# A joint weight product moved among the last scores of the first group, two fewer scores ahead of the attention loop, and the turn of the maxima put behind the value products

## The chip, the cores and the metric

One Trainium2 chip, eight cores, one program on all of them with no exchange between cores: each core computes 256 of the 2 x 1024 output rows. The metric is the device time in microseconds (us) of the slowest core. TensorE, VectorE, ScalarE and GpSimd are called PE, DVE, ACT and POOL in the profile's rows; SP issues most of the transfers, and PEld is TensorE's load of the stationary operand.

## The reference

Two blocks of a diffusion transformer on x (2, 1024, 256) with 16 heads of 16 channels. Cut to what the change touches:

```python
x = x_q + (cross_attention(ada_ln(x_q), ada_ln(ctx)) @ Wp + bp)      # block 0
xn = ada_ln(x)                                                       # block 1
x = x + (self_attention(xn) @ sa_ow + sa_ob)
q = x @ ca_qw + ca_qb                                                # query of the second cross attention
x = x + (cross_attention(q, ctx) @ ca_ow + ca_ob)
x = x + (gelu(ada_ln(x) @ ffn_w1 + b1) @ ffn_w2 + b2)
```

The self attention needs keys of all 1024 rows and queries of the core's own 256. The query of the second cross attention is linear in the self attention's output, so the kernel multiplies the output weight `sa_ow` by the query weight `ca_qw` beforehand: this is the joint product Wo Wq.

## The kernel before, in words

**Two passes of scores.** The softmax subtracts the row maximum, and the second pass takes the scores the other way round (keys on the partitions), where the maximum can't be formed. So the 16 heads go in four groups (g = 0 to 3), and each group needs 16 *score products* (`sa_scores`, line 720; 128 queries of a head by 512 keys, in one PSUM bank), from each of which DVE takes the maxima (`sa_maximum`, line 1172). After the 16th, DVE joins the two halves of the keys (`sa_join_maxima`, line 1178, both operands in SBUF), TensorE turns the 8 columns of maxima into rows (`sa_turn_maxima`, line 727), DVE takes them out (line 1185), and SP copies them as one more row onto the queries `qm` of the group (line 337, semaphore `sa_max_in`). Only then can the group's second pass start.

**The loop.** There are 32 steps, 8 to a group (kb = 0 to 7). A step makes two *weight products* (`sa_weights`, line 734), which ACT turns into exponentials, and some score products for later groups (`step_units`: two a step, three in the steps of `CAUGHT_UP`). Each odd step from step 3 makes two steps' *value products* (`sa_attend`, line 744, 16 small matmuls in all). Below, S is a score product, W a weight product (always a pair), A the value products of two steps, T the turn of the maxima, J one of the four joint products (two passes of 256 columns, line 816), and K a filling matmul that nobody reads (`keep_clock`, line 592). CV stands for the context's value product (line 494), which follows the first T. S13 is the score product number 13, counted from 0; W(8) is the pair of step 8. A double step is an even step and the odd one behind it.

**What sets the order.** Each engine's queue is written by hand. Score products, turns and outputs are numbered as jobs and rotate over three PSUM banks (`JOBS`, `next_job`): a job can start when the job three before it has been taken by DVE. `EARLY` is the number of score products made ahead of the loop (22), and `JOIN_MAX` and `TURN_MAX` are the steps of a group (kb) in which the next group's maxima are joined (3) and turned (5).

**Beside it.** POOL loads the two weights of the feed-forward part as soon as the first two groups' rows of maxima have landed. When the last score product (S63) is done it copies the second of them to half of the split (line 455), a pass over 128 x 2048 elements of SBUF.

Of the kernel before, what the change touches and what calls it, by code (L numbers as in the profile page):

```python
# [12 lines left out]
P = 128  # L13
CORES = 8
NB, L, D = 2, 1024, 256
# [9 lines left out]
DB = D // P  # L25
# [11 lines left out]
NG = H // HG  # L37
UNITS = HG * OB
J_BANKS, T_BANKS, PV_BANK = (2, 3, 1), (4, 5, 6, 7), 0
JOIN_MAX, TURN_MAX, TURN_OUT = 3, 5, 7  # L40
EARLY_TURN = 25
ROWS_TURN = 22
QUERY_STEPS = (28, 30)
# [26 lines left out]
def build(nc, t, out):  # L70
    with ExitStack() as ctx:
# [32 lines left out]
        w_ca = sb("w_ca", [4, DB, D])  # L104
# [33 lines left out]
        w_soT = w_p0[:]  # L138
# [22 lines left out]
        ps = ctx.enter_context(nc.psum_tensor("ps", [P, 8, CH], F32))  # L161

        def bank(c, k):
# [4 lines left out]
        kv0_in, wq_in, wp_in, own_in, ffn_in = sem("kv0_in"), sem("wq_in"), sem("wp_in"), sem("own_in"), sem("ffn_in")  # L168
# [21 lines left out]
        k_full, k_high, k_low, v_full, v_taken, v_ready = (  # L190
            sems("k_full"), sems("k_high"), sems("k_low"), sems("v_full"), sems("v_taken"), sem("v_ready"))
# [9 lines left out]
        joint_full, joint_ready, cq_full, cq_high, cq_low = (  # L201
            sem("joint_full"), sem("joint_ready"), sem("cq_full"), sem("cq_high"), sem("cq_low"))
# [31 lines left out]
        FIRST = UNIT.index((0, 1, UNITS - 1)) + 1  # L234

        EARLIEST = 3
        EARLY = FIRST + 6
        CAUGHT_UP = (2, 3)
        ALL_UNITS = NG * NC * UNITS

        def step_units(t):
# [24 lines left out]
        JOINT_BANK = SA_VALUE_BANKS[1][0]  # L266
# [201 lines left out]
        def _(pe):  # L468
# [14 lines left out]
            def context_keys(a):  # L483
                for o in range(DB):
                    for d in range(DB):
                        w = w_kv0[:, d, o * P:(o + 1) * P] if a == 0 else w_ca[:, 1, d, o * P:(o + 1) * P]
                        last = nc.tensor.matmul(ps[:, CTX_KEY_BANK[a], o * LK:(o + 1) * LK], w, ctxT[:, a, d, 0, :],
                                                start=(d == 0), stop=(d == DB - 1))
                last.then_inc(ctx_k_full, 1)
# [99 lines left out]
            def keep_clock(n, k):  # L589

                for _ in range(n):
                    nc.tensor.matmul(ps[:, k, :], pick[0:MAX_ROW, 0, :], ka[0:MAX_ROW, 0, 0:CH], start=True, stop=True)
# [120 lines left out]
            def sa_scores(u):  # L713
                g, h, n = UNIT[u]
                hp, s, i = n // (2 * OB), n // OB % 2, n % OB
                if n == 0:
                    pe.wait_ge(ka_in[h][g], 16 * 2 * len(MOVED))
                    pe.wait_ge(qm_in[g], 16 * len(MET))
                next_job(("scores", u))
                nc.tensor.matmul(job_bank(("scores", u)), qm[0:MAX_ROW, g, hp, s, i * P:(i + 1) * P],  # L720
                                 ka[0:MAX_ROW, 2 * g + s, h * CH:(h + 1) * CH], start=True,
                                 stop=True).then_inc(sa_job_full, 1)

            def sa_turn_maxima(g):
                next_job(("maxima", g))
                pe.wait_ge(sa_max_joined, g + 1)
                nc.tensor.transpose(job_bank(("maxima", g))[0:UNITS, 0:P], negmax_g[:, g % 2, :],
                                    ident).then_inc(sa_job_full, 1)
# [9 lines left out]
            def sa_attend(step):  # L738
                g, kb = step // TB, step % TB
                pe.wait_ge(sa_exp_done, (step + 1) * 2)  # L740
                if kb == 0 and g > 0:
                    pe.wait_ge(sa_pv_taken, g)
                for j in range(HG):
                    last = nc.tensor.matmul(ps[32 * j:32 * j + 32, PV_BANK, 0:OWN],  # L744
                                            v_grp[:, kb, g * HG + j, :], sa_probs[:, step % 4, j, :],
                                            start=(kb == 0), stop=(kb == TB - 1))
                last.then_inc(sa_pv_done, 1)
# [34 lines left out]
            u = 0  # L782
# [17 lines left out]
                    u += 1  # L800
            pe.wait_ge(k_low[1], DB)
            context_keys(1)
            while u <= FIRST:
                sa_scores(u)
                keep_clock(1, T_BANKS[3])
                u += 1
            sa_turn_maxima(0)
            pe.wait_ge(v_taken[0], 2)
            context_values(1)
            pe.wait_ge(wp_in, 16 * 2)  # L810
            pe.wait_ge(v_taken[1], 1)
            for u in range(FIRST + 1, EARLY):
                sa_scores(u)
                n = u - FIRST - 1
                if n < DB * DB:
                    last = nc.tensor.matmul(ps[:, JOINT_BANK, n // DB * D:(n // DB + 1) * D],
                                            w_soT[:, n % DB, n // DB * P:(n // DB + 1) * P], w_ca[:, 0, n % DB, :],
                                            start=(n % DB == 0), stop=(n % DB == DB - 1))
                    if n == DB * DB - 1:
                        last.then_inc(joint_full, 1)  # L820
                else:
                    keep_clock(1, T_BANKS[3])
            pe.wait_ge(joint_ready, 1)
            keep_clock(1, T_BANKS[3])
            pe.wait_ge(ktx_step, 4)
# [4 lines left out]
            for g in range(NG):  # L830
                pe.wait_ge(sa_max_in[g % 2], 16 * (g // 2 + 1))
                for kb in range(TB):
                    step = g * TB + kb
                    for s in range(2):
                        sa_weights(g, kb, s)
                    for u in step_units(step):
                        sa_scores(u)
                    if step == LAG + 1:
                        pe.wait_ge(v_ready, TB)
                    if kb == TURN_MAX and g + 1 < NG:  # L840
                        sa_turn_maxima(g + 1)
                    if step > LAG and step % ATTENDED == ATTENDED - 1:
                        for earlier in range(step - LAG - 1, step - LAG - 1 + ATTENDED):
                            sa_attend(earlier)
                    if step == ROWS_TURN:
                        sa_turn_rows()
                    if kb == TURN_OUT and g > 0:
                        sa_turn_out(g - 1)
                    if step == EARLY_TURN:
                        pe.wait_ge(sa_job_taken, JOB["out", 1] + 1)  # L850
                        for i in range(OB):
                            last = nc.tensor.transpose(ps[:, TURNED_BANK, i * P:(i + 1) * P], attn[:, i, 0:P], ident)
                        last.then_inc(aT_full, 1)
                    if step in QUERY_STEPS:
                        pe.wait_ge(aT_ready, 1)
                        pe.wait_ge(sa_job_taken, JOB["rows", 0] + 1)
                        query_early(0, QUERY_STEPS.index(step))
# [677 lines left out]
```

## Time and profile before

| | |
|---|---|
| median of 3 runs | 185.68 us (185.54 to 186.56) |
| the profiled execution's own time | 185.42 us |
| its span, slowest core (core 3) | 183.6 us |
| spans of the eight cores | 181.4 to 183.6 us |
| busy: PE, DVE, ACT, POOL | 171.4, 110.0, 85.2, 41.3 us |

The span runs from the first to the last instruction of the core; 1.8 us lie around it. In the rows of a timeline the columns are: start in us, busy us, engine, line, operation, out<-in, shape, number of instructions merged, and in brackets the idle time before them with what ended it. Instructions of TensorE overlap, so the distance of two starts is the better measure of what one costs.

### The profile page before, as it was taken

What the parts mean: (1) busy time and instruction counts of PE and PEld (TensorE: products, weight loads), DVE (VectorE), ACT (ScalarE), POOL (GpSimd) and SP (SyncE); (2) the same over time, 40 slices, a digit from 0 to 9 for tenths busy, and PEclk for the clock granted to TensorE, in tenths of its full rate; (3) what the DMA queues carried; (4) which work ended last, traced back from release to release, by engine and by line L of the source; (5) the groups of instructions that cost most, each with busy time, mean ns of one, the idle gap of its engine ahead of it and who ended that gap; (6) DMA issues with size and microseconds to landing.
All of it is one profiled execution on the core that took longest, in us unless ns stands there. A gap on an engine that the chain in (4) does not pass through costs nothing.

```text
span 183.6 us, 3102 instructions; the slowest of 8 cores (181.4 to 183.6 us)
## 1 busy us (share of the span) xinstructions
PE 171.4 (93%) x1189; PEld 117.1 (64%) x1189; DVE 110.0 (60%) x256; ACT 85.2 (46%) x177; POOL 41.3 (22%) x53
## 2 busy tenths in 40 slices
PE   6598989999899999999989999999999999999994
PEld 2154466666686685658866455655556577778993
DVE  3634996355343747757987978789720028293680
ACT  5014594703443335424306466665779732701820
POOL 2220669400000202006696001000420072005000
PEclk9958999999999999999999999999999999999999
DMA  6999768795000000597947507200000000000001
GB/s 141 289 274 317 258 145 197 269 280 140 0 0 4 0 2 0 127 212 193 214 100 181 207 4 209 105 6 0 0 4 0 2 5 0 0 0 4 0 0 57
DMA packets 7455, 18.12 MB, mean 99 GB/s; under 512 B 1456, under 2 KB 2064, under 8 KB 6928
## 3 DMA queue, kind: packets, MB, share of 16 engines
q1 hardware_dynamic: 7072, 15.76, 31.8%
q0 software_dynamic: 288, 2.10, 3.3%
q8 instruction: 9, 0.15, 0.4%
q10 hardware_dynamic: 80, 0.07, 0.1%
q14 instruction: 6, 0.05, 0.1%
HBM read 9.75 MB, written 0.26 MB: 54 GB/s over the span
## 4 chain that ended last, share of the span: by engine, by line
PE 80%; DVE 11%; DMA 4%; issue 2%; ACT 1%; SPq 0%; DVEq 0%
PE ps L744 9%; PE ps L734 8%; PE ps L720 7%; PE ps L507 7%; PE ps L519 6%; DVE negmax_half L1172 5%; PE ps L963 4%; PE ps L575 4%; DMA w_ada<-in_w_ada 4%; PE ps L584 4%; PE ps L973 3%; PE ps L501 2%; PE ps L565 2%; PE ps L548 2%; PE ps L768 2%; PE ps L536 2%
## 5 line engine op out<-in xcount | busy, mean ns | idle before, releaser
L1172 DVE TENSOR_REDUCE negmax_half<-ps 128x1 f32<-128x512 f32 x64 | 40.0, 683 | 9.9 <-PE ps L720 9.5
L1437 ACT ACTIVATE probs<-ps 128x512 f32<-128x512 f32 x64 | 33.2, 605 | 13.1 <-PE ps L734 12.9
L720 PE MATMUL ps<-ka,qm 96*128 96x512 f32 x64 | 24.9, 451 | 0.6 <-issue 0.4
L734 PE MATMUL ps<-qm,ka 97*128 97x512 f32 x64 | 21.3, 422 | 0.0
L353 POOL TENSOR_TENSOR rstd<-spread,minus_half 128x4 f32<-128x4 f32 (+1 forms) x6 | 5.2, 867 | 53.2 <-DVE spread L1016 39.7
L744 PE MATMUL ps<-probs,w_ada 128*32 128x256 f32 x256 | 17.1, 385 | 0.0
L720 PEld LDWEIGHTS ps<-ka,qm 96*128 96x128 f32 x64 | 12.0, 188 | 7.4 <-DVE negmax_half L1172 4.2
L1320 ACT ACTIVATE probs<-ps 128x512 f32<-128x512 f32 x16 | 8.5, 599 | 13.2 <-PE ps L540 13.2
L734 PEld LDWEIGHTS ps<-qm,ka 97*128 97x128 f32 x64 | 10.7, 189 | 5.8 <-issue 3.3
L1034 DVE TENSOR_REDUCE negmax<-ps 128x16 f32<-128x1024 f32 x8 | 9.7, 1221 | 6.4 <-PE ps L519 6.1
L519 PE MATMUL ps<-kbd,qkT 128*128 128x512 f32 x48 | 12.1, 397 | 1.4 <-DVE qkT L1026 1.4
L519 PEld LDWEIGHTS ps<-kbd,qkT 128*128 128x128 f32 x48 | 8.7, 188 | 4.4 <-issue 2.7
L1310 ACT ACTIVATE qkT<-ps,small 128x512 fp32r<-128x512 f32 x8 | 5.5, 685 | 12.8 <-PE ps L507 12.8
L744 PEld LDWEIGHTS ps<-probs,w_ada 128*32 128x32 f32 x256 | 6.7, 109 | 6.8 <-ACT probs L1437 2.6
L367 POOL TENSOR_TENSOR x_tok<-x_tok,bc 128x512 f32<-128x512 f32 (+1 forms) x5 | 8.5, 1707 | 3.2 <-PE ps L762 2.6
L1304 ACT ACTIVATE xT<-ps,ada_b,ada_a 128x512 f32<-128x512 f32 x8 | 5.9, 772 | 5.7 <-PE ps L501 5.6
L1191 DVE RECIPROCAL rec_g<-ps 128x8 f32<-128x8 f32 x4 | 0.8, 208 | 12.3 <-PE ps L753 12.3
L599 PE MATMUL ps<-xT 128*128 128x512 f32 x8 | 6.8, 977 | 1.4 <-DVE xT L1092 1.4
L584 PE MATMUL ps<-w_sa,xT 128*128 128x256 f32 x32 | 8.2, 382 | 0.0
L428 POOL TENSOR_TENSOR w_ada<-w_ada,bc 128x256 f32<-128x256 f32 x8 | 5.7, 731 | 10.2 <-ACT w_ada L1331 10.2
L963 PE MATMUL ps<-w_kv,xT 128*128 128x128 f32 x64 | 7.6, 277 | 0.0
L575 PE MATMUL ps<-w_p,outT 128*128 128x256 f32 x32 | 7.6, 385 | 0.0
(173 smaller groups left out, 307.0 us busy)
## 6 DMA issues: line engine op xcount, KB each, us to landing
ka<-qkT SPq DMA_DIRECT2D x48, 128.0 KB, 2.4
w_ada<-in_w_ada SPq DMA_DIRECT2D x4, 512.0 KB, 7.7
qm<-probs SPq DMA_DIRECT2D x12, 128.0 KB, 2.3
x_tok<-in_x SPq DMA_DIRECT2D x2, 512.0 KB, 8.5
w_sa<-in_w_sa SPq DMA_DIRECT2D x1, 1024.0 KB, 15.1
w_ca<-in_w_ca SPq DMA_DIRECT2D x1, 1024.0 KB, 7.8
xT<-in_w POOLq DMA_DIRECT2D x1, 1024.0 KB, 6.2
xh<-in_w POOLq DMA_DIRECT2D x1, 1024.0 KB, 6.2
```

The source lines that it names most:

```text
L367: nc.gpsimd.tensor_tensor(rows, rows, bc[:, BROAD.index(name)].unsqueeze(1).to_broadcast([P, n, D]), ALU.add).then_inc(done, 1)
L507: last = nc.tensor.matmul(bank(c, 2 + o), w[:, d, o * P:(o + 1) * P], xT[:, d, c * CH:(c + 1) * CH], start=(d == 0), stop=(d == DB - 1))
L519: last = nc.tensor.matmul(bank(c, i % 2 * 2 + d), qkT[:, l, d, at:at + P], kbd[:, 0, r, d, :], start=(k == 0), stop=(k == len(PRODUCTS) - 1))
L575: last = nc.tensor.matmul(bank(c, 2 + i // 2)[:, i % 2 * D:(i % 2 + 1) * D], outT[:, d, at:at + P], w_p0[:, d, :], start=(d == 0), stop=(d ...
L584: last = nc.tensor.matmul(ps[:, SA_VALUE_BANKS[c][i // 2], i % 2 * D:(i % 2 + 1) * D], xT[:, d, at:at + P], w_sa[:, 2, d, :], start=(d == ...
L720: nc.tensor.matmul(job_bank(("scores", u)), qm[0:MAX_ROW, g, hp, s, i * P:(i + 1) * P], ka[0:MAX_ROW, 2 * g + s, h * CH:(h + 1) * CH], sta ...
L734: nc.tensor.matmul(ps[:, T_BANKS[u % len(T_BANKS)], :].rearrange("p (e n) -> p e n", e=2), ka[0:MAX_ROW + 1, 2 * g + s, kb * P:(kb + 1) * ...
L744: last = nc.tensor.matmul(ps[32 * j:32 * j + 32, PV_BANK, 0:OWN], v_grp[:, kb, g * HG + j, :], sa_probs[:, step % 4, j, :], start=(kb == 0 ...
L963: last = nc.tensor.matmul(ps[:, 2 * i + f // 4, f % 4 * P:(f % 4 + 1) * P], w_1[:, d, f * P:(f + 1) * P], x2T[:, d, i * P:(i + 1) * P], st ...
L1034: nc.vector.tensor_reduce(negmax[:, c, i, :], ps[:, k:k + 2, :].rearrange("p d (h k) -> p (d h) k", k=LK), AX.X, ALU.max, negate=True).the ...
L1172: nc.vector.tensor_reduce(negmax_half[:, h, g, n:n + 1], job_bank(("scores", u)), AX.X, ALU.max, negate=True).then_inc(sa_job_taken, 1)
L1437: nc.scalar.activation(to, ps[:, T_BANKS[u % len(T_BANKS)], :], ACT.Exp, scale=SCALE).then_inc(sa_exp_done, 1)
```

## The change

Three edits. The four J go between S13 and S16, where before each of S13 to S16 had a K behind it. `EARLY` falls from 22 to 20 and `CAUGHT_UP` from steps 2 and 3 to steps 3 and 4, so 20 score products are made ahead of the loop, 29 (before: 32) by the end of step 3, and the last ones in step 20 (before: 19). `JOIN_MAX` goes from 3 to 4 to match, and T stands behind A in step 5 of each group, no longer ahead of it.

```diff
-JOIN_MAX, TURN_MAX, TURN_OUT = 3, 5, 7
+JOIN_MAX, TURN_MAX, TURN_OUT = 4, 5, 7
...
-        EARLY = FIRST + 6
-        CAUGHT_UP = (2, 3)
+        EARLY = FIRST + 4
+        CAUGHT_UP = (3, 4)
...
             context_keys(1)
+            pe.wait_ge(wp_in, 16 * 2)
+            pe.wait_ge(v_taken[1], 1)
+            for n in range(DB * DB):
+                sa_scores(u)
+                last = nc.tensor.matmul(ps[:, JOINT_BANK, n // DB * D:(n // DB + 1) * D],
+                                        w_soT[:, n % DB, n // DB * P:(n // DB + 1) * P], w_ca[:, 0, n % DB, :],
+                                        start=(n % DB == 0), stop=(n % DB == DB - 1))
+                u += 1
+            last.then_inc(joint_full, 1)
             while u <= FIRST:
                 sa_scores(u)
                 keep_clock(1, T_BANKS[3])
...
             context_values(1)
-            pe.wait_ge(wp_in, 16 * 2)
-            pe.wait_ge(v_taken[1], 1)
             for u in range(FIRST + 1, EARLY):
                 sa_scores(u)
-                n = u - FIRST - 1
-                if n < DB * DB:
-                    last = nc.tensor.matmul(ps[:, JOINT_BANK, n // DB * D:(n // DB + 1) * D],
-                                            w_soT[:, n % DB, n // DB * P:(n // DB + 1) * P], w_ca[:, 0, n % DB, :],
-                                            start=(n % DB == 0), stop=(n % DB == DB - 1))
-                    if n == DB * DB - 1:
-                        last.then_inc(joint_full, 1)
-                else:
-                    keep_clock(1, T_BANKS[3])
+                keep_clock(1, T_BANKS[3])
...
-                    if kb == TURN_MAX and g + 1 < NG:
-                        sa_turn_maxima(g + 1)
                     if step > LAG and step % ATTENDED == ATTENDED - 1:
                         for earlier in range(step - LAG - 1, step - LAG - 1 + ATTENDED):
                             sa_attend(earlier)
+                    if kb == TURN_MAX and g + 1 < NG:
+                        sa_turn_maxima(g + 1)
```

The changed kernel has one line less, so lines of DVE, ACT and late PE work are numbered one lower in it.

The first place is TensorE's queue ahead of the loop, from S15 on (720 is S, 592 is K, 816 or 807 is J, 727 is T, 494 is CV). Before:

```order
L720 MATMUL ps<-ka,qm 128x512
L592 MATMUL ps<-ka,pick 128x512
L720 MATMUL ps<-ka,qm 128x512
L592 MATMUL ps<-ka,pick 128x512
L727 MATMUL ps<-small,negmax_g 8x128
L494 MATMUL ps<-w_ca,ctxT 128x256 x2
L720 MATMUL ps<-ka,qm 128x512
L816 MATMUL ps<-w_ca,w_p 128x256
L720 MATMUL ps<-ka,qm 128x512
```

After:

```order
L720 MATMUL ps<-ka,qm 128x512
L807 MATMUL ps<-w_ca,w_p 128x256
L720 MATMUL ps<-ka,qm 128x512
L807 MATMUL ps<-w_ca,w_p 128x256
L727 MATMUL ps<-small,negmax_g 8x128
L494 MATMUL ps<-w_ca,ctxT 128x256 x2
L720 MATMUL ps<-ka,qm 128x512
L592 MATMUL ps<-ka,pick 128x512
L720 MATMUL ps<-ka,qm 128x512
```

J has changed places with K across T, and behind T there are three pairs of S and K where there were five pairs, four of them with J.

The second place is the loop around the last score products, steps 18 to 21 (734 is W, 744 is A). Before:

```order
L734 MATMUL ps<-qm,ka 128x512 x2
L720 MATMUL ps<-ka,qm 128x512 x2
L734 MATMUL ps<-qm,ka 128x512 x2
L720 MATMUL ps<-ka,qm 128x512 x2
L744 MATMUL ps<-probs,w_ada 32x256 x8
L734 MATMUL ps<-qm,ka 128x512 x4
L727 MATMUL ps<-small,negmax_g 8x128
L744 MATMUL ps<-probs,w_ada 32x256 x8
```

After:

```order
L734 MATMUL ps<-qm,ka 128x512 x2
L720 MATMUL ps<-ka,qm 128x512 x2
L734 MATMUL ps<-qm,ka 128x512 x2
L720 MATMUL ps<-ka,qm 128x512 x2
L744 MATMUL ps<-probs,w_ada 32x256 x8
L734 MATMUL ps<-qm,ka 128x512 x2
L720 MATMUL ps<-ka,qm 128x512 x2
L734 MATMUL ps<-qm,ka 128x512 x2
L744 MATMUL ps<-probs,w_ada 32x256 x8
L727 MATMUL ps<-small,negmax_g 8x128
```

The last two S have moved from step 19 into step 20, one W ahead of the last group's T, and T has moved behind A.

The third place is DVE's queue around the last two joins (1172 is a maximum, 1178 a join, 1185 the taking of the turned maxima). Before:

```order
L1185 CAST maxT_g<-ps 8x128
L1172 TENSOR_REDUCE negmax_half<-ps 128x1 x4
L1191 RECIPROCAL rec_g<-ps 128x8
L1194 TENSOR_TENSOR w_q<-ps,rec_g 128x64 x2
L1172 TENSOR_REDUCE negmax_half<-ps 128x1 x8
L1178 TENSOR_TENSOR negmax_g<-negmax_half 128x8
L1185 CAST maxT_g<-ps 8x128
```

After:

```order
L1184 CAST maxT_g<-ps 8x128
L1171 TENSOR_REDUCE negmax_half<-ps 128x1 x4
L1190 RECIPROCAL rec_g<-ps 128x8
L1193 TENSOR_TENSOR w_q<-ps,rec_g 128x64 x2
L1171 TENSOR_REDUCE negmax_half<-ps 128x1 x10
L1177 TENSOR_TENSOR negmax_g<-negmax_half 128x8
L1184 CAST maxT_g<-ps 8x128
```

The last join now follows ten maxima and not eight; it still comes directly behind the maximum of S63.

## Rows read from the trace of the kernel before

**Rows 1.** The page: the chain that ended last, shares by engine.

```profile
PE 80%; DVE 11%; DMA 4%; issue 2%; ACT 1%; SPq 0%; DVEq 0%
```

**Rows 2.** Timeline of PE, from S13 to the loop's first W.

```profile
90.58 0.48 PE L720 MATMUL ps<-ka,qm 96*128 96x512 f32 x1
...
93.38 0.27 PE L727 MATMUL ps<-small,negmax_g 128*8 128x128 f32 x1 [0.69 <-DVE negmax_g L1178]
...
94.16 0.59 PE L720 MATMUL ps<-ka,qm 96*128 96x512 f32 x1
...
96.83 0.58 PE L720 MATMUL ps<-ka,qm 96*128 96x512 f32 x1
...
98.21 0.68 PE L734 MATMUL ps<-qm,ka 97*128 97x512 f32 x2
```

**Rows 3.** Timeline of DVE in the same stretch and the loop's first steps.

```profile
93.02 0.21 DVE L1178 TENSOR_TENSOR negmax_g<-negmax_half 128x8 f32<-128x8 f32 x1
...
94.96 3.18 DVE L1172 TENSOR_REDUCE negmax_half<-ps 128x1 f32<-128x512 f32 x5
99.17 6.07 DVE L1172 TENSOR_REDUCE negmax_half<-ps 128x1 f32<-128x512 f32 x10 [1.02 <-PE ps L720]
```

**Rows 4.** Timeline of PE, steps 3 to 6: A, W, T, W.

```profile
103.93 1.07 PE L744 MATMUL ps<-probs,w_ada 128*32 128x256 f32 x16
104.93 0.73 PE L734 MATMUL ps<-qm,ka 97*128 97x512 f32 x2
...
107.28 0.27 PE L727 MATMUL ps<-small,negmax_g 128*8 128x128 f32 x1
...
108.48 0.73 PE L734 MATMUL ps<-qm,ka 97*128 97x512 f32 x2
```

**Rows 5.** Issue of the maxima rows on SP (SPq), groups 0 and 1.

```profile
94.05 0.77 SPq L337 DMA_DIRECT2D qm<-maxT_g  x1
...
108.63 0.70 SPq L337 DMA_DIRECT2D qm<-maxT_g  x1
```

**Rows 6.** Timeline of POOL: what waited for group 1's row to land.

```profile
110.77 0.53 POOL L451 DMA_DIRECT2D xh<-in_w  x1 [11.40 <-DMA qm<-maxT_g]
```

**Rows 7.** Timeline of PE, steps 18 to 24, around the last S and T.

```profile
128.13 0.73 PE L734 MATMUL ps<-qm,ka 97*128 97x512 f32 x2
128.71 0.63 PE L720 MATMUL ps<-ka,qm 96*128 96x512 f32 x2
...
129.64 0.75 PE L720 MATMUL ps<-ka,qm 96*128 96x512 f32 x2
...
131.32 1.19 PE L734 MATMUL ps<-qm,ka 97*128 97x512 f32 x4
132.59 0.27 PE L727 MATMUL ps<-small,negmax_g 128*8 128x128 f32 x1
...
133.79 0.74 PE L734 MATMUL ps<-qm,ka 97*128 97x512 f32 x2
...
136.56 1.18 PE L734 MATMUL ps<-qm,ka 97*128 97x512 f32 x4
```

**Rows 8.** Timeline of DVE, the last maxima and the last join.

```profile
129.14 2.48 DVE L1172 TENSOR_REDUCE negmax_half<-ps 128x1 f32<-128x512 f32 x4 [0.69 <-PE ps L720]
131.65 0.79 DVE L1178 TENSOR_TENSOR negmax_g<-negmax_half 128x8 f32<-128x8 f32 x1
```

**Rows 9.** Timeline of POOL beside the first and beside the last join.

```profile
92.17 2.04 POOL L373 TENSOR_TENSOR kbd<-ktx_high,small 128x512 fp32r<-128x512 f32 x2
...
130.53 1.89 POOL L455 CAST qkT<-xh 128x2048 fp32r<-128x2048 f32 x1 [19.23 <-PE ps L720]
```

**Rows 10.** Stretches: PE, PEld, DVE, ACT, POOL busy (count), granted clock, DMA.

```profile
0.00:8.70 8.70, 5.27 (x10) 1.80 (x10) 4.58 (x17) 2.43 (x3) 2.08 (x9) 1.00 0.77 211
8.70:15.50 6.80, 6.02 (x43) 3.63 (x43) 1.96 (x10) 1.88 (x4) 1.03 (x1) 0.50 0.99 292
86.00:98.20 12.20, 11.29 (x54) 8.83 (x53) 10.51 (x19) 2.62 (x6) 10.01 (x14) 1.00 0.72 169
```

## The prediction

> **What bounds the kernel now.** I read the chain that ended last first: 80% of it is TensorE and 11% DVE [rows 1], so a microsecond is won only where TensorE stands still or waits its turn. Then the timelines of PE and DVE side by side over what the change touches.
>
> Ahead of the loop [rows 2, 3] the reader is to see three things. T stands 0.69 us until DVE has joined the maxima. Behind T, CV takes 94.16 - 93.38 = 0.78 us; then a pair of S and J costs (96.83 - 94.16) / 4 = 0.67 us, where a pair of S and K ahead of T costs (93.38 - 0.69 - 90.58) / 4 = 0.53. And W(0) starts at 98.21, 4.83 us behind T. DVE has nothing to do for 1.02 us around that point, and then takes ten maxima in 6.07 us, 0.607 each, without a gap: in steps 0 to 3 TensorE is ahead of DVE and waits for banks. So DVE's rate sets when A of step 3 starts (103.93 [rows 4]).
>
> From step 4 on it is the other way. A double step lasts 131.32 - 128.13 = 3.19 us on TensorE [rows 7], of which DVE needs 2.48 for its four maxima [rows 8]: TensorE bounds it and DVE has 0.7 us to spare. With a T in it the double step lasts 108.48 - 104.93 = 3.55 [rows 4].
>
> **Part 1: J among S13 to S16.** Four pairs at 0.67 from 90.58 end at 93.26, before T's 93.38, so TensorE has the room: J goes where it would stand at T anyway. What is late next is DVE: an S followed by J gives its result late. S21 starts at 96.83 and the last of the five maxima ends at 94.96 + 3.18 = 98.14 and so starts, at 0.68 us for one, at 97.46: 0.63 behind the S. S15 would start at 91.92, its maximum at 92.55, and the join at 93.16 to 93.24 against 93.02 [rows 3]. I take 0.2 us; the bounds are 0 (DVE not held up) and, with the whole difference of the four pairs, 4 x 0.14 = 0.6. T then stands at 93.6.
>
> **Part 2: W(0).** After: CV 0.78, three pairs of S and K 1.59, one K of half a pair's length 0.26: TensorE is ready at 96.2. But group 0's row must have landed. SP issues it 94.05 - 93.38 = 0.67 behind T [rows 2, 5]. The nearest row for landing is group 1's: issued at 108.63, POOL's next instruction, which waited for it, at 110.77 [rows 5, 6], 2.14 us at most. So W(0) at 93.6 + 0.67 + 2.14 = 96.4, with 96.2 as the lower bound, and the wait for the row takes the place of the wait for J's copy. That is 1.8 us earlier. Queued behind W(0) are S20 and S21, and DVE waits for them: it ends S19 at about 97.0 and resumes 99.17 - 98.21 = 0.96 behind W(0), at 97.4.
>
> **Part 3: steps 0 to 3.** Nine S, not ten. Before, the tenth needed the seventh taken: 99.17 + 7 x 0.607 = 103.42, and A started 0.51 later. After, the ninth needs the sixth: 97.4 + 3.64 + 0.51 = 101.5. A is 2.4 us earlier. TensorE's own work there is no bound: four W and nine S, by the lengths of part 4, are 4.0 us, over by 100.5.
>
> **Part 4: steps 4 and 5.** Five S, not four, and T behind A. A ends at 102.5 (1.00 us [rows 4]). W 0.58 and three S 0.70, then W and S (two S and a W take 129.64 - 128.71 = 0.93, some 0.23 to an S and 0.47 to a W), and the last S needs the maximum two before it: DVE starts at 103.1 + 0.43 (128.71 to 129.14 [rows 7, 8]), has three done at 105.3 with two needed at 104.7, and A follows 0.51 behind that, at 105.2. A ends at 106.2; by then the join is done (105.5), so T does not wait and W(6) starts 0.20 later at 106.4, against 108.48 [rows 4]. **Gain 2.05 us.** The row of group 1: DVE is through with S33 at about 106.8 and takes the row by 107.05; landed 109.2. W(8) is due at 106.4 + 3.19 = 109.6, so the cover holds with 0.4 us to spare, and if landing took 1 us longer it would cost 0.6.
>
> **Part 5: group 2's T** (steps 12 and 13): ahead of A it makes a double step 3.55 us, of which T itself is 0.20 (133.79 - 132.59 = 1.20 with A's 1.00 [rows 7]) and the rest, 3.55 - 3.39 = 0.16, is a wait for DVE. Behind A that wait lies under it. **Gain 0.16.**
>
> **Part 6: the last S in step 20, beside POOL's copy.** Count from W(20) = 0. Before (W at 131.32, no S, T at 132.59) the double step lasts 133.79 - 131.32 = 2.47. After: S62 and S63 start at 0.58 (128.13 to 128.71) and are through at 1.21; POOL's copy starts 0.14 behind the last S (129.64 + 0.75 to 130.53 [rows 7, 9]) and lasts 1.89: 1.35 to 3.24. DVE takes the two maxima from 1.01 to 2.25 and comes to the join at 2.28. TensorE: two S 0.47, W(21) from 1.05, A from 1.5, ready for T at 2.5. What does the join cost beside the copy? In the row of before it took 0.79 us, from 131.65 to 132.44, and the copy ended at 132.42; the first join took 0.21 [rows 3, 8, 9]. I read it as held until the copy is through: join done at 3.26, T 0.15 later (132.44 to 132.59) at 3.41, next W at 3.61. **Loss 3.61 - 2.47 = 1.14 us**, of which two S are 0.47; T stands 0.9 us. If the row instead showed a join that is merely slow at 0.79, it would be done at 3.07 and the loss would be 0.95. If it costs 0.21, T starts at 2.65 and the loss is 0.38: these are the bounds.
>
> The Trainium skill, page "SBUF — State Buffer", section "Who interferes with whom", says that a DVE instruction with two SBUF inputs contends with a GpSimd instruction that reads SBUF, and that whoever issues first has the shared ports for its whole length while the other fully blocks. By that rule the first of the three readings holds, the sum loses 1.14 here, and the change pays for moving the last scores beside the copy.
>
> The last group's row: T at 3.41, issued 0.67 later as group 0's was, landed 2.14 after that at 6.2; W(24) is due at 3.61 + 136.56 - 133.79 = 6.38. Just covered.
>
> **Costed at nothing.** The POOL loads come no later than now. Steps 22 to 31 and all behind them keep their order and shift as a whole. The two K that are gone (0.47 us) are inside parts 1 and 2.
>
> **Sum.** 2.05 + 0.16 - 1.14 = 1.07 us less. On the profiled execution, 185.42 - 1.07 = 184.35; its own time is 0.26 below the median of the three runs, on which it would be 184.6. I forecast 184.4, as 2.14 us for landing is an upper bound. With part 1 at 0.6 and the rows landing late the gain is about 0.3; with part 1 at 0, W(0) at 96.2 and the join at 0.21 it is 2.2.
>
> **The rivals.** (a) *The join is not held by the copy.* For it: beside the first join POOL was at work as well (92.17 to 94.21), and that took 0.21 [rows 3, 9]. Against it: that was two instructions, with a boundary near 93.2, just where the join ended. Gain 2.05 + 0.16 - 0.38 = 1.8: 183.7.
>
> (b) *The front gains less.* The S with J behind them hold DVE by the full 0.6, or a row lands so late that W(0) or W(8) stands; DVE is the engine that becomes the bound further into steps 4 and 5. The 1.02 us of DVE's idle time are then won in half. Gain 0.3 to 0.8: 185.1. For it: three covers of 0.2 to 0.4 us in parts 4 and 6, each reckoned from rows of other steps.
>
> (c) *Slower: TensorE's clock.* The K and J ahead of W(0) are fewer, and TensorE stands about 0.3 us at W(0). Early in the program the granted clock is 0.50 for 6.80 us, the level of 1.2 GHz, after a stretch in which PE was busy for 5.27 of 8.70 us [rows 10]. If the clock fell as long here, 3.4 us of work would be lost, and with the gain of 1.07 the kernel would be 2.3 slower: 187.8. It decides from 1.07 x 2 = 2.1 us at the lower clock. Against it: the stretch before W(0) keeps 11.29 of 12.20 us busy at a clock of 1.00 though T stands 0.69 us in it [rows 2, 10].
>
> **How the numbers follow.** Chances: the forecast (184.0 to 184.8) 0.52, (a) 0.14, (b) 0.27, (c) 0.07. About 0.5%, 0.9 us, is what a measurement of this kernel can tell from no change. The forecast lies close to that edge, so a fifth of it counts as no change: faster 0.41 + 0.14 + 0.03 of (b) = 0.58; same 0.11 + 0.23 = 0.34; slower 0.08, (c) and a little of (b). The range takes in (a) and (b), with their bounds: 183.4 to 185.9.
>
> **What would show it.** W(0) 2.8 us behind T (before 4.83), released by the transfer of `maxT_g`; DVE's idle time ahead of the loop's first maximum below 0.5 us (1.02); from T to the W of step 6, 12.8 us (15.1). The group-2 double step at 3.4 us. The last join at about 1.0 us, ending with POOL's copy, and T behind it with some 0.9 us of TensorE idle, the double step at 3.6. The prediction is wrong if the last join takes 0.2, if W(8) or W(24) is released by the transfer, or if any granted clock behind 86 us is below 1.

## The result, and the profile after

The changed kernel takes 184.81 us (median of 20 runs) where the kernel before takes 186.15 in the same runs: ratio 0.9917, 95% interval 0.9897 to 0.9936. The ratios leave out slow runs, in which cores of one die work at a lower clock or which last over 1.5% longer than the fastest. A second set of runs gave 0.9949 (0.9916 to 0.9981). The kernel is faster by 0.8% in the first set, 1.5 us of 186.15, and by 0.5%, 0.9 us, in the second; the intervals overlap. The sum of 1.07 us is a ratio of 0.9942 and the forecast of 184.4 us one of 0.9931, both between the two.

The page of the changed kernel: the chain that ended last, by engine, then the largest group of DVE.

```profile
PE 76%; DVE 11%; DMA 6%; ACT 2%; issue 2%; SPq 1%; DVEq 0%; ACTq 0%
...
L1171 DVE TENSOR_REDUCE negmax_half<-ps 128x1 f32<-128x512 f32 x64 | 40.4, 683 | 9.4 <-PE ps L720 9.2
```

TensorE still makes the chain [rows 1]. The profiled run's slowest core is core 3 in both profiles, so the following rows can be laid beside those of before. Timeline of PE on core 3, from S13 to W(0):

```profile
91.10 0.48 PE L720 MATMUL ps<-ka,qm 96*128 96x512 f32 x1
91.41 0.60 PE L807 MATMUL ps<-w_ca,w_p 128*128 128x256 f32 x2
91.66 0.59 PE L720 MATMUL ps<-ka,qm 96*128 96x512 f32 x1
...
92.99 0.58 PE L720 MATMUL ps<-ka,qm 96*128 96x512 f32 x1
93.41 0.59 PE L807 MATMUL ps<-w_ca,w_p 128*128 128x256 f32 x2
94.89 0.27 PE L727 MATMUL ps<-small,negmax_g 128*8 128x128 f32 x1 [0.88 <-DVE negmax_g L1177]
95.00 1.03 PE L494 MATMUL ps<-w_ca,ctxT 128*128 128x256 f32 x4
...
97.57 0.70 PE L734 MATMUL ps<-qm,ka 97*128 97x512 f32 x2
```

and SP's issue of the row of maxima:

```profile
95.56 0.78 SPq L337 DMA_DIRECT2D qm<-maxT_g  x1
```

The pairs of S and J run at (92.99 - 91.66) / 2 = 0.67 us as reckoned, but T does not stand at S13 + 3.02 as forecast: it stands at + 3.79, 0.88 us idle behind DVE's join. From T on the front is as forecast: W(0) 2.68 us behind T (before 4.83 [rows 2], forecast 2.8), and 2.01 behind the row's issue. DVE and POOL on core 3 show what held the join:

```profile
93.67 1.07 DVE L1177 TENSOR_TENSOR negmax_g<-negmax_half 128x8 f32<-128x8 f32 x1
...
98.53 5.47 DVE L1171 TENSOR_REDUCE negmax_half<-ps 128x1 f32<-128x512 f32 x9 [0.18 <-PE ps L720]
```

```profile
92.68 2.04 POOL L373 TENSOR_TENSOR kbd<-ktx_high,small 128x512 fp32r<-128x512 f32 x2
94.68 2.04 POOL L373 TENSOR_TENSOR kbd<-ktx_low,small 128x512 fp32r<-128x512 f32 x2
```

The join starts 0.99 us behind the first pair of POOL's products and ends with it (94.74 against 94.72). Before, it started 0.85 behind, was through in 0.21 and ended 0.02 behind the middle of the pair's row (93.23 against 92.17 + 1.04), where the first product ends [rows 3, 9]. A join that meets nothing takes 0.17, as the next one shows, so by its end the 0.21 of before was held too, by 0.04. On core 0 of the same execution, the same two views:

```profile
91.70 0.17 DVE L1177 TENSOR_TENSOR negmax_g<-negmax_half 128x8 f32<-128x8 f32 x1
```

```profile
90.71 2.07 POOL L373 TENSOR_TENSOR kbd<-ktx_high,small 128x512 fp32r<-128x512 f32 x2
```

Here the join came in between POOL's two products (also 0.99 behind their start), took 0.17, and POOL's pair took 2.07, 0.03 longer. Who comes first is a toss: cores 0, 5, 6 and 7 had the free join, cores 1 to 4 the held one, and all eight joins start 0.99 to 1.00 behind the start of the pair. DVE's idle time ahead of the loop's first maximum is 0.18 (1.02 in [rows 3]).

The end of the scores on core 3, steps 20 to 22, to be read beside [rows 7]: PE, DVE, POOL.

```profile
129.93 0.73 PE L734 MATMUL ps<-qm,ka 97*128 97x512 f32 x2
130.50 0.63 PE L720 MATMUL ps<-ka,qm 96*128 96x512 f32 x2
130.97 0.63 PE L734 MATMUL ps<-qm,ka 97*128 97x512 f32 x2
131.53 1.07 PE L744 MATMUL ps<-probs,w_ada 128*32 128x256 f32 x16
133.33 0.27 PE L727 MATMUL ps<-small,negmax_g 128*8 128x128 f32 x1 [0.73 <-DVE negmax_g L1177]
133.36 0.72 PE L734 MATMUL ps<-qm,ka 97*128 97x512 f32 x2
```

```profile
132.26 0.93 DVE L1177 TENSOR_TENSOR negmax_g<-negmax_half 128x8 f32<-128x8 f32 x1
```

```profile
131.27 1.89 POOL L455 CAST qkT<-xh 128x2048 fp32r<-128x2048 f32 x1 [20.39 <-PE ps L720]
```

The last join took 0.93 and ended (133.19) with POOL's copy (133.16), as the last one of before had [rows 8, 9]. The double step lasts 3.43 us against 2.47 before.

The time of a whole run also contains what the cores do ahead of all this: the point where the context's key product (line 487) starts lies between 87.4 and 90.3 us on the eight cores. So the runs below are compared by a stretch as well: from that start, the row's "start us", to W(22). It is 43.96 to 44.02 us on every core before. The measure leaves out nothing that the change touches, as everything behind W(22) keeps its order and length (183.6 - 133.79 = 49.8 us on core 3 before, 183.1 - 133.36 = 49.7 after; 49.7 to 50.0 on every core of every kernel in the table but the one with the turn undone, of which more below).

| kernel | stretch, first join free | first join held | last join | ratio to before (95%) |
|---|---|---|---|---|
| before | 43.96 to 44.02 (8 cores) | | 0.78 to 0.79 | 1 |
| changed | 42.13 to 42.18 (4) | 43.05 to 43.08 (4) | 0.93 | 0.9917 (0.9897 to 0.9936) |
| changed, again | 42.11 to 42.17 (4) | 43.06 to 43.09 (4) | 0.93 | 0.9949 (0.9916 to 0.9981) |
| turn alone | 42.90 to 42.99 (8) | | 0.78 to 0.79 | 0.9925 (0.9897 to 0.9952) |
| J alone | 42.89 to 42.93 (5) | 43.80 to 43.82 (3) | 0.78 to 0.79 | 0.9969 (0.9942 to 0.9996) |
| changed, turn undone | 44.64 to 45.60 (6) | 45.59 to 45.85 (2) | 0.93 | 1.0105 (1.0063 to 1.0148) |
| the same, copy late | 43.84 to 43.88 (4) | 44.75 to 44.77 (4) | 0.17 | 1.0036 (1.0008 to 1.0063) |
| changed, copy late | 41.36 to 41.43 (3) | 42.29 to 42.32 (5) | 0.17 | 0.9896 (0.9873 to 0.9918) |
| changed, spread late | 42.11 to 42.20 (8) | | 0.93 | 0.9919 (0.9891 to 0.9947) |
| changed, both late | 41.38 to 41.44 (8) | | 0.17 | 0.9857 (0.9821 to 0.9893) |
| both late, again | 41.37 to 41.42 (8) | | 0.17 | 0.9863 (0.9838 to 0.9889) |
| changed, copy in eight | 41.38 to 41.41 (2) | 42.26 to 42.32 (6) | 0.17 | one run, 183.88 us |
| changed, fill in its place | 41.38 to 41.39 (3) | 42.25 to 42.31 (5) | 0.17 | one run, 184.29 us |

Except where the turn is undone, the stretch of one kind of core repeats within 0.1 us, far finer than the ratios, whose intervals are 0.4% to 0.9% wide. Most of the findings stand on it.

### The profile page after: what moved, and what is told of

It is laid out like the page before. It is cut to its first block, busy times and chain, and to the rows that moved or that the text cites. A ratio compares the mean times of both kernels' runs of the same rounds, so it can differ in the third digit from the quotient of the medians.

```text
span 183.1 us, 3098 instructions; the slowest of 8 cores (179.6 to 183.1 us)
## 1 busy us (share of the span) xinstructions
PE 170.4 (93%) x1187; PEld 116.3 (64%) x1187; DVE 111.2 (61%) x256; ACT 85.1 (46%) x177; POOL 41.3 (23%) x53
## 4 chain that ended last, share of the span: by engine, by line
PE 76%; DVE 11%; DMA 6%; ACT 2%; issue 2%; SPq 1%; DVEq 0%; ACTq 0%
PE ps L744 8%; PE ps L734 8%; PE ps L720 7%; PE ps L507 7%; PE ps L519 6%; DMA w_ada<-in_w_ada 4%; PE ps L962 4%; PE ps L575 4%; DVE negmax_half L1171 4%; PE ps L972 3%; PE ps L565 2%; PE ps L548 2%; PE ps L584 2%; PE ps L768 2%; PE ps L501 2%
## 5 line engine op out<-in xcount | busy, mean ns | idle before, releaser
L599 PE MATMUL ps<-xT 128*128 128x512 f32 x8 | 7.8, 1101 | 1.4 <-DVE xT L1091 1.4
```

## The experiments

The theory after the comparison (A): TensorE gains at the front and at each turn, and loses wherever a join meets a GpSimd instruction that is at work, since the join is held until that instruction ends. The rivals: the join is slow at its place for another reason; the two share the memory and both go slower; the cores differ by their transfers; all of the gain lies in the front. The edits below are shown against the changed kernel, but for that of the turn alone, which is shown against the kernel before.

**GpSimd's copy behind the last join** (`cast_late`).

```diff
             pool.wait_ge(sa_job_full, JOB["scores", ALL_UNITS - 1] + 1)
+            pool.wait_ge(sa_max_joined, NG)
             nc.gpsimd.tensor_copy(w_2_parts[0], w_2).then_inc(ffn_split, 1)
```

> The changed kernel, with GpSimd's copy of the feed-forward weight also waiting for the last join of maxima. Theory A (the join is held until GpSimd's instruction ends): the last join takes 0.17 to 0.21 us in place of 0.93, the double step of steps 20 and 21 falls from 3.43 to about 2.7 us, and the kernel gains 0.7 us on the changed one, 2.2 us on the one before (ratio 0.988). Theory B (the join is slow there for another reason, such as its place behind the last maxima): it stays near 0.9 us and nothing is gained.

The last join takes 0.17 on all cores and the stretch shrinks by 0.77 us, free (42.15 to 41.38) and held (43.07 to 42.30) alike. The ratio, 0.9896, is 0.2% below the changed kernel's and its interval touches it. That the join is slow for its place is refuted.

**GpSimd's spreading of the context keys behind the first join** (`spread_late`).

```diff
             low_context(1)
+            pool.wait_ge(sa_max_joined, 1)
             spread_heads(1, 0, ktx_high[:, 1].bitcast(F32), kbd_high)
```

> The changed kernel, with GpSimd's four products that spread the context keys (line 373) waiting for the first join. Theory A: the first join takes 0.17 us on all eight cores, where it took 1.07 on four of them; from the end of the context's key product to the turn of the maxima all cores need 3.7 us, as the four lucky ones did, and not 4.6. The slowest core gains 0.5 to 0.9 us on the changed kernel where it was an unlucky one: ratio to before 0.988. Theory B (the two groups of cores differ in something else, such as the transfers): the turn still comes at 3.7 us on some cores and 4.6 on others.

All eight cores have the free join, T 3.70 us behind the key product's start, and the stretch of the lucky ones. So the cores of the changed kernel differ by this alone. The expected ratio of 0.988 was not seen: 0.9919 is no better than the changed kernel. With half of the cores lucky anyway, and the start of the stretch spread over 2.9 us, the slowest core can be slow for what it did earlier; that this hides the gain is argued and not shown.

**Both waits** (`both_late`), and the same kernel once more in the last set of runs (`both_again`).

> The changed kernel with both waits, so that no join meets a GpSimd instruction. Theory A: the two gains add, 1.2 to 1.6 us on the changed kernel, about 3 us on the one before (ratio 0.984), and every join takes about 0.2 us. Theory B: within 0.5 us of the changed kernel. GpSimd's later work (its weight loads among it) has room and costs nothing by either.

The gains add in the stretch: 41.40 on all cores, 2.6 us less than before and 0.75 or 1.67 less than the changed kernel. The two ratios, 0.9857 and 0.9863, agree. These are the rows of PE, DVE and POOL at the last turn, core 6 of the repeated kernel (lines two higher):

```profile
129.29 0.73 PE L736 MATMUL ps<-qm,ka 97*128 97x512 f32 x2
...
131.93 0.27 PE L729 MATMUL ps<-small,negmax_g 128*8 128x128 f32 x1
131.96 0.70 PE L736 MATMUL ps<-qm,ka 97*128 97x512 f32 x2
```

```profile
131.62 0.17 DVE L1179 TENSOR_TENSOR negmax_g<-negmax_half 128x8 f32<-128x8 f32 x1
```

```profile
131.95 1.89 POOL L457 CAST qkT<-xh 128x2048 fp32r<-128x2048 f32 x1 [21.76 <-DVE negmax_g L1179]
```

T stands directly behind A, the double step lasts 2.67 us in place of 3.43, and the copy runs beside the next steps.

**The turn alone** (`turn_only`): the kernel before with T behind A, scores, J, `EARLY` and `JOIN_MAX` as they were.

```diff
-                    if kb == TURN_MAX and g + 1 < NG:
-                        sa_turn_maxima(g + 1)
                     if step > LAG and step % ATTENDED == ATTENDED - 1:
                         for earlier in range(step - LAG - 1, step - LAG - 1 + ATTENDED):
                             sa_attend(earlier)
+                    if kb == TURN_MAX and g + 1 < NG:
+                        sa_turn_maxima(g + 1)
```

> The kernel before with only the third edit, the turn of the maxima behind the value products. By the trace of the changed kernel a turn there costs 0.03 us in place of 0.37 ahead of them: 0.34 us won in each of groups 1 and 2, and 0.2 to 0.3 in group 3, where it also waited for the join. Gain 0.9 us, ratio 0.995. By the prediction's price (0.16 for groups 1 and 2, the turn itself still 0.20): gain 0.3 to 0.5 us, ratio 0.998.

1.04 us less in the stretch, on all cores, close to the first of the two prices. This one edit gives more than the whole change gives on a core with a held join (0.93), and its ratio of 0.9925 can't be told from the changed kernel's. A turn of it, then W(20) and W(22), core 5:

```profile
108.44 1.07 PE L744 MATMUL ps<-probs,w_ada 128*32 128x256 f32 x16
109.44 0.27 PE L727 MATMUL ps<-small,negmax_g 128*8 128x128 f32 x1
109.47 0.70 PE L734 MATMUL ps<-qm,ka 97*128 97x512 f32 x2
...
131.89 1.19 PE L734 MATMUL ps<-qm,ka 97*128 97x512 f32 x4
...
134.04 0.71 PE L734 MATMUL ps<-qm,ka 97*128 97x512 f32 x2
```

W starts 0.03 us behind T; ahead of A it is 0.20 from T to A, and a wait before it (W(6) starts 3.55 behind W(4) there [rows 4]; with T behind A it is 3.21). The last join is long here as well (0.78), but A covers it: steps 20 and 21 take 134.04 - 131.89 = 2.15 us for 2.47.

**J alone** (`j_only`): the four J among S13 to S16, everything else as before (22 scores ahead of the loop, the five behind T with K behind each).

```diff
-JOIN_MAX, TURN_MAX, TURN_OUT = 4, 5, 7
+JOIN_MAX, TURN_MAX, TURN_OUT = 3, 5, 7
...
-        EARLY = FIRST + 4
-        CAUGHT_UP = (3, 4)
+        EARLY = FIRST + 6
+        CAUGHT_UP = (2, 3)
...
+                    if kb == TURN_MAX and g + 1 < NG:
+                        sa_turn_maxima(g + 1)
                     if step > LAG and step % ATTENDED == ATTENDED - 1:
                         for earlier in range(step - LAG - 1, step - LAG - 1 + ATTENDED):
                             sa_attend(earlier)
-                    if kb == TURN_MAX and g + 1 < NG:
-                        sa_turn_maxima(g + 1)
```

> The kernel before with only the joint product moved among the last four scores of the first group; 22 scores ahead of the loop, catching up in steps 2 and 3, the turn ahead of the value products. Theory A (VectorE sets when the value products of step 3 start, and its idle time of 1.0 us goes): 1.1 us less from the first turn on, of which 0.1 is given back where the first join is free and 1.0 where GpSimd's product holds it: 42.9 us or 43.8 us to the first weight product of step 22 (43.98 before), ratio 0.994 to 0.999 by the slowest core's luck. Theory B (nothing, as the maxima are as many): 43.98.

42.9 and 43.8, as expected, and with the turn still ahead of the value products. Moving J brings the toss with it: it delays the join from 0.85 to 0.99 us behind the start of GpSimd's products, one of which lasts about 1.02.

**The changed kernel with the turn undone** (`front_only`): T ahead of A again, the rest as changed.

```diff
+                    if kb == TURN_MAX and g + 1 < NG:
+                        sa_turn_maxima(g + 1)
                     if step > LAG and step % ATTENDED == ATTENDED - 1:
                         for earlier in range(step - LAG - 1, step - LAG - 1 + ATTENDED):
                             sa_attend(earlier)
-                    if kb == TURN_MAX and g + 1 < NG:
-                        sa_turn_maxima(g + 1)
```

> The changed kernel with its third edit undone: the turn of the maxima ahead of the value products, the rest as changed. Theory A (the third edit carries the gain, since the last join is held until GpSimd's copy ends and the value products are what covers it): steps 20 and 21 take about 4.4 us, groups 1 and 2 pay 0.34 us each for the turn, and from the context's key product to the first weight product of step 22 it takes 43.8 us on cores whose first join is free and 44.7 where it is held, against 43.98 before: ratio 1.000 to 1.004. Theory B (the front carries the gain, as the prediction's sum had it with 2.05 of 1.07 us): at most 0.5 us are lost against the changed kernel, ratio 0.995.

Slower than before by 1%, worse than either theory said. Two things were not in the sum. With the join one step later, T ahead of A waits for it in every group. And around the last turn, where TensorE stands longest, the clock falls on most cores. PE on core 5, the turn of group 2 and that of group 3:

```profile
116.83 0.73 PE L734 MATMUL ps<-qm,ka 97*128 97x512 f32 x2
...
119.47 0.27 PE L727 MATMUL ps<-small,negmax_g 128*8 128x128 f32 x1 [0.39 <-DVE negmax_g L1177]
119.67 1.07 PE L744 MATMUL ps<-probs,w_ada 128*32 128x256 f32 x16
120.67 0.73 PE L734 MATMUL ps<-qm,ka 97*128 97x512 f32 x2
...
133.80 0.27 PE L727 MATMUL ps<-small,negmax_g 128*8 128x128 f32 x1 [1.73 <-DVE negmax_g L1177]
```

and the stretches of core 5, then of core 0 (columns as in [rows 10], the granted clock behind the counts):

```profile
128.00:133.00 5.00, 4.06 (x28) 2.22 (x26) 4.05 (x7) 3.88 (x8) 1.26 (x1) 1.00 0.00 0
133.00:135.50 2.50, 1.70 (x19) 0.94 (x20) 0.93 (x2) 0.06 (x1) 0.63 (x1) 1.00 0.00 0
135.50:139.00 3.50, 3.50 (x23) 1.78 (x21) 0.69 (x1) 2.17 (x4) 1.26 (x1) 0.51 0.02 6
```

```profile
135.50:139.00 3.50, 3.50 (x40) 1.78 (x40) 0.99 (x4) 2.82 (x7) 1.07 (x1) 1.00 0.02 5
```

and the next A behind that turn's, core 5, then core 0:

```profile
137.43 1.79 PE L744 MATMUL ps<-probs,w_ada 128*32 128x256 f32 x16
```

```profile
135.60 1.07 PE L744 MATMUL ps<-probs,w_ada 128*32 128x256 f32 x16
```

The double step of group 2 lasts 3.84 us (3.55 before, 3.21 in the changed kernel). After the stand of 1.73 us, core 5 works at a granted clock of 0.51, the level of 1.2 GHz. The same A takes 1.79 us there and 1.07 on core 0, which stood as long and kept its clock (the windows of the two cores hold other parts of the work, so their counts are not to be compared). In the records of the granted clock six of the eight cores, all but 0 and 1, show such a fall, of 3.41 us each; on core 3 it begins in the last 0.15 us of the stand, on the others 0.8 to 1.7 us behind T. Most of it can lie behind W(22), outside the stretch: from the key product to the end of the span these six cores take 1.4 to 1.7 us longer than core 0 or 1 with the same kind of join. Without the fall the stretch is 44.64 or 45.59 us, 0.8 to 0.9 above what theory A had.

**The same with the copy late** (`front_cast_late`).

> The changed kernel with the turn ahead of the value products and GpSimd's copy behind the last join. In the kernel with only the turn undone, TensorE stood 1.73 us at the last turn and its granted clock then fell to 0.50 for 3.41 us on six of eight cores. Theory A (that stand is made by the copy, and the clock follows the stand): the last join takes 0.17 us, TensorE stands 0.9 to 1.0 us, steps 20 and 21 take 3.8 us in place of 4.6, and no granted clock falls there: 43.8 us from the context's key product to the first weight product of step 22 on lucky cores, ratio to before 1.000 to 1.003. Theory B (the clock falls because fewer filling matmuls are left): it still falls.

TensorE stands 0.97 us at the last turn, no core's clock falls there, and steps 20 and 21 take 3.84 us. PE, core 0:

```profile
128.41 0.74 PE L735 MATMUL ps<-qm,ka 97*128 97x512 f32 x2
...
131.04 0.27 PE L728 MATMUL ps<-small,negmax_g 128*8 128x128 f32 x1 [0.97 <-DVE negmax_g L1178]
131.24 1.07 PE L745 MATMUL ps<-probs,w_ada 128*32 128x256 f32 x16
132.25 0.73 PE L735 MATMUL ps<-qm,ka 97*128 97x512 f32 x2
```

Both kernels have the same K, so the fall goes with the longer stand and not with the missing K. Even so the kernel is no faster than before. It is the second edit that needs the third: J alone, with the turn where it was, takes 42.91 us on a free core, and with the second edit added 44.64.

**The copy in eight instructions** (`cast_split`), in the changed kernel.

```diff
-            nc.gpsimd.tensor_copy(w_2_parts[0], w_2).then_inc(ffn_split, 1)
+            for f in range(FB):
+                last = nc.gpsimd.tensor_copy(w_2_parts[0][:, f], w_2[:, f])
+            last.then_inc(ffn_split, 1)
```

> The changed kernel with GpSimd's copy of 2048 elements cut into eight of 256, the same work in eight instructions. Theory A (a join is held until the GpSimd instruction in flight ends): the last join takes 0.2 to 0.45 us in place of 0.93 although GpSimd is at work all the time, and steps 20 and 21 take about 2.8 to 3.0 us in place of 3.43. Theory B (the two share the memory and both go slower while both are at work): the join stays near 0.9 us.

Core 7, POOL and DVE:

```profile
131.01 2.81 POOL L456 CAST qkT<-xh 128x256 fp32r<-128x256 f32 x8 [20.42 <-PE ps L722]
```

```profile
131.99 0.17 DVE L1179 TENSOR_TENSOR negmax_g<-negmax_half 128x8 f32<-128x8 f32 x1
```

POOL is at work for 2.81 us around the join, longer than with one instruction (1.89), and the join takes 0.17 on all eight cores. Two that merely slowed each other would have shown it here. The lower end of what was expected for the join was 0.2; a piece lasts 2.81 / 8 = 0.35, and on every core the join starts about 0.1 us ahead of the end of one, so that a hold to that end does not show in its 0.17.

**A fill in the copy's place** (`memset_beside`): the copy waits for the last join, and GpSimd fills a tile of the same size at its old place, which reads nothing.

```diff
-            nc.gpsimd.tensor_copy(w_2_parts[0], w_2).then_inc(ffn_split, 1)
+            nc.gpsimd.memset(outT[:], 0.0)
+            pool.wait_ge(sa_max_joined, NG)
+            nc.gpsimd.tensor_copy(w_2_parts[0], w_2).then_inc(ffn_split, 1)
```

> The changed kernel with GpSimd's copy waiting for the last join, and in its old place a fill of another 128 x 2048 tile that reads nothing. If only a GpSimd instruction that reads SBUF holds a join (the Trainium skill, SBUF - State Buffer, section Who interferes with whom), the last join takes 0.17 us beside the fill, and steps 20 and 21 about 2.7 us. If any GpSimd instruction does, the join ends with the fill.

Core 0, POOL and DVE:

```profile
131.43 1.81 POOL L455 MEMSET outT<- 128x2048 f32 x1 [20.42 <-PE ps L722]
```

```profile
132.43 0.17 DVE L1179 TENSOR_TENSOR negmax_g<-negmax_half 128x8 f32<-128x8 f32 x1
```

The join runs through the middle of a fill of 1.81 us in 0.17. An instruction of GpSimd that only writes does not hold it, and both that did, the product and the copy, read SBUF. The Trainium skill, page "SBUF — State Buffer", section "Who interferes with whom", says that such a DVE instruction contends with a GpSimd instruction that reads SBUF and not with one that only writes it; this run agrees.

**The changed kernel again** (`after_again`) and **both late again** (`both_again`), side by side.

> The changed kernel itself, run again beside the next one. Which cores find their first join held is a matter of about 0.03 us, so the set should differ from the first profile (cores 1 to 4), while each core shows 42.15 or 43.07 us from the context's key product to the first weight product of step 22 and nothing between. Ratio to before 0.992.

> The changed kernel with both GpSimd waits, run again beside the changed kernel. All eight cores at 41.4 us from the context's key product to the first weight product of step 22; ratio to before 0.986, 0.5% or more below the changed kernel's.

In the repeated profile the held cores are 1, 3, 4 and 6, no longer 1 to 4, with the two stretches and nothing between. In the same set of runs the ratios are 0.9949 (0.9916 to 0.9981) and 0.9863 (0.9838 to 0.9889): the intervals are apart, and the kernel with both waits is faster than both others, 183.51 us against 185.31 and 186.16.

## Why the prediction was right, and where it was not

The time of 184.81 us lay in the range, 0.4 above the forecast, beside a kernel before that took 186.15 in these runs and not 185.68; in the terms of the prediction it is 0.9917 x 185.68 = 184.1. The ledger (gain at the front, small gain at the turns, loss beside GpSimd's copy) is what the traces show. Its sum of 1.07 us lies between the 0.93 us of a core with the held join and the 1.83 of one with the free join, and that it lies there is partly luck: four of its terms were mis-sized.

- **Part 1** was wrong where it counts. It took 0.2 us for DVE's later join, with 0.6 as the bound. The join did come 0.14 us later against GpSimd's products, and T 0.09 later on the free cores (3.70 behind the key product, 3.61 before). But on half of the cores it ran into the second of two GpSimd products and T came 0.99 later. The row that shows that product stood ahead of the prediction [rows 9] and was used only as evidence in rival (a); that a join which is 0.1 us later meets the next instruction was not worked out. The bound was too narrow.
- **Part 2** held: W(0) 2.65 to 2.69 us behind T for 2.81, since 2.14 us for landing was an upper bound (W(0) starts 2.01 behind the issue).
- **Parts 3 and 4** had the mechanism right: W(4), which follows A of step 3, comes 2.68 us earlier with the first join free and 1.75 with it held, for 2.4, and steps 4 and 5 give back 0.27 for 0.35. With the first join free, W(6) comes 2.41 us earlier (16.30 behind the key product's start, 18.71 before), with it held 1.47, for a forecast of 2.05. The W behind T on core 3 starts at 107.53, 12.64 behind the first T, for 12.8. No row landed late; W(8) did not wait.
- **Part 5** was right in its mechanism and too small: 0.34 us for 0.16. It left T's own 0.20 as it was. T behind A takes not only the wait away but most of its own 0.20, down to 0.03.
- **Part 6** was right in its mechanism. The copy starts 1.34 behind W(20) (1.35 forecast), the join is done at 3.26 (3.26), T starts at 3.40 (3.41). Only what follows T was off: W at 3.43 and not 3.61, so the loss is 0.96 and not 1.14. The second reading (a join merely slow at 0.79) would have lost 0.95; that the measured loss is as much is chance, for that reading has the join done at 3.07. The reading that the join is held to the copy's end, against a fixed 0.79, was borne out: 0.93 here, 0.17 with the copy gone, 0.17 with it cut up. What the prediction cites there from the Trainium skill, page "SBUF — State Buffer", section "Who interferes with whom", agrees with this for a GpSimd instruction that was first. For the other way round, a join that was first, the trace shows GpSimd's pair 0.03 us longer (2.07 for 2.04), less than the 0.17 that the join lasts in its row.
- **Rival (a)**, the join not held, fell. **Rival (b)**, a front that gains less, came true in part on the held cores (1.47 for 2.05, and 0.93 in all where it had 0.3 to 0.8), though by a mechanism that it didn't name (0.9 us from GpSimd, where it had J's delay and late rows). **Rival (c)** did not happen in the changed kernel, where TensorE stands 0.88 and 0.73 us at most with the clock at 1.00; its mechanism is real, as the kernel with the turn undone showed, but at the last turn and not at W(0), and its price, half of the time at the lower clock, fits the 1.4 to 1.7 us that a fall of 3.41 us cost there. One of the signs that the prediction gave for being wrong was met to the letter: core 2 of the changed kernel shows a granted clock of 0.50 in the last 0.3 us of its span. Two cores of the kernel before show the same in their last 0.6 us, and TensorE has no work left there in either, so this sign told nothing of the change.

Free: 2.41 + 0.34 - 0.96 = 1.79 of the measured 1.83. Held: 1.47 + 0.34 - 0.96 = 0.85 of 0.93. What the slowest of eight cores gains lies between; 1.5 us was measured in the first set of runs and 0.9 in the second.

The forecast also missed how the gain divides. T behind A alone gives 1.04 us. The other two edits together give 0.8 us more on a free core and take 0.1 on a held one, and without T behind A they make the kernel slower.

Whether the second edit (two scores fewer ahead of the loop) gains anything in the changed kernel was not tried: no run has the first and the third without it. If their gains add, that kernel would take 42.91 - 1.04 = 41.87 us in the stretch on a free core, an estimate, where the changed kernel takes 42.15. The rows say where the second edit pays: by W(6) it is 1.0 us ahead of the first and third alone (16.30 behind the key product against 17.64 - 0.34), but steps 20 and 21 take 3.43 us with it and 2.15 with the turn alone. Of these 1.28 us, 0.77 go when GpSimd's copy waits, so it may be worth its place only together with that wait.

Left open: why T costs 0.03 us ahead of W and 0.20 ahead of A. The load of a larger stationary operand behind it might cover it; no run here tried that.

## What to carry to other kernels

A tiny vector instruction with two SBUF operands on the path to TensorE ends only with the GpSimd instruction reading SBUF that it meets; so put GpSimd's reads of SBUF behind it by a semaphore (in the stretch, one wait each gave 0.77 and, on the held cores, 0.9 us here), or cut them up. When a change shifts such an instruction by a tenth of a microsecond, lay its new place against GpSimd's timeline, instruction by instruction, on all cores. And put a step that waits for another engine behind work that is ready: it pays for its wait there, and a long stand of TensorE may cost the clock on top. And when a change has several edits, run them one by one and in pairs: one of them may be living off another.

## What the runs showed of the hardware that was not expected

- A join of DVE and the next product of GpSimd that start within 0.02 us of each other make a program's cores fall into two kinds: 42.15 or 43.07 us for the same stretch, nothing between, and other cores in the next execution.
- With a stand of 1.73 us of TensorE came 3.41 us at 1.2 GHz on six cores of eight, beginning from 0.15 us before its end to 1.7 us behind it; stands of 0.97, 0.88 and 0.73 us were not on any.
- A turn of 8 columns costs 0.03 us between value products and weight products, and 0.20 in front of value products.
